# Router logits with stationary weights, a three-pair ring and another order of a fused attention and expert kernel

### What does this kernel compute?

```python
xn = layernorm(x)                                  # x: 4 x 2048 x 256, f32
h = layernorm(xn) * norm_w + norm_b
q, k, v = split(h @ qkv_w.T + qkv_b)
o = ((q @ k.T) / sqrt(256)) @ v                    # no softmax
attn = xn + o @ proj_w.T + proj_b
score = softmax(xn @ Wg + bg)                      # 16 experts
gate, idx = max(score), argmax(score)
pos = rank of the token among the tokens of its expert
keep = pos < 512                                   # capacity of an expert
y = relu(xn[slot] @ W1[e] + b1[e]) @ W2[e] + b2[e] # 512 tokens of each expert
out = x + attn + where(keep, y[idx, pos] * gate, 0)
```

### What does the change do?

The router product is turned round: the 32 columns of the weights (high and low part) are the stationary operand, and four tiles of turned z, 512 columns, stream past. Its result, 32 x 512, is copied to SBUF by ScalarE and turned back by four transposes. The ring of z has three pairs. All logits use one bank, the streamed product and the prefix sums another, so a prefix sum has to be read before the next product that follows it. The weight folding, the chain to M, the routing steps and the prefix sums stand at other places of the engines' orders; in batch 3 `out_pair` comes first and the transposes are two pairs ahead. The second buffer for gathered tokens is cleared by GpSimd after batch 2 is stored, and the records are read back ahead of the first store of batch 2.

```diff
-RING = 4
+RING = 3
...
+PREFIX_BEFORE = {(1, 1): 1, (2, 1): 2, (3, 0): 3, (3, 2): 4, (3, 3): 4}
...
-            store(2, halves[0])
             sp.wait_ge(meta_scattered, NB * J * 16)
             sp.dma_start(rec[:].rearrange("p (e m) -> p e m", e=E),
                          table.rearrange("(e p s) m -> p e (s m)", e=E, s=S)).then_inc(rec_loaded, 16)
+            store(2, halves[0])
...
+            pool.wait_ge(xg_cleared, 1)
+            gather_x(0, 0)
+            pool.wait_ge(o_stored[2], 32)
+            nc.gpsimd.memset(xg[1][:], 0.0).then_inc(xg_cleared, 1)
             pool.wait_ge(xg_cleared, 2)
-            gather_x(0, 0)
             gather_x(1, 1)
...
-                for j in (2 * k, 2 * k + 1):
-                    to = logit_bank(u)[:, (j - j0) * 2 * E:(j - j0 + 1) * 2 * E]
-                    rows = slice(j * P, (j + 1) * P)
-                    for c in range(KC):
-                        mm(to, zT_hi[ZT_OF[b]][:, c, rows], wg2[:, c, :], start=(c == 0), stop=False)
-                        last = mm(to, zT_lo[ZT_OF[b]][:, c, rows], wg2[:, c, :], start=False, stop=(c == KC - 1))
...
+                columns = slice(4 * n * P, (4 * n + 4) * P)
+                for c in range(KC):
+                    mm(lt_ps[0:2 * E, :], wg2[:, c, :], zT_hi[ZT_OF[b]][:, c, columns], start=(c == 0), stop=False)
+                    last = mm(lt_ps[0:2 * E, :], wg2[:, c, :], zT_lo[ZT_OF[b]][:, c, columns], start=False, stop=(c == KC - 1))
+                last.then_inc(lt_done, 1)
+
+            def turn_logits(b, n):
+                u = unit_of(b, n)
+                pe.wait_ge(lt_saved, PAIRS // 2 * b + n + 1)
+                if 4 * n == UNITS[u][1] and u > 0:
+                    pe.wait_ge(logits_read, u)
+                for j in range(4 * n, 4 * n + 4):
+                    last = nc.tensor.transpose(lg_ps[:, j * 2 * E:(j + 1) * 2 * E],
+                                               lgT[:, (j - 4 * n) * P:(j - 4 * n + 1) * P], ident[0:2 * E, 0:2 * E])
...
             for k in range(PAIRS):
-                if k + 1 < PAIRS:
-                    transposes(3, k + 1)
-                gram(3, k)
                 out_pair(0, k)
-                if k > 0:
-                    logits(3, k - 1)
                 if k == 1:
+                    prefix(2, 12)
+                if k == 6:
+                    prefix(3, 14)
+                if k in (2, 4):
+                    logits(3, k // 2 - 1)
+                if k + 1 < PAIRS:
+                    gram(3, k + 1)
+                if k + 2 < PAIRS:
+                    transposes(3, k + 2)
+                if k in (2, 4):
+                    turn_logits(3, k // 2 - 1)
...
                 if k == 5:
-                    prefix(4)
+                    prefix(4, 16)
...
+            def save_lt(b, n):
+                act.wait_ge(lt_done, PAIRS // 2 * b + n + 1)
+                nc.scalar.activation(lgT[:], lt_ps[0:2 * E, :], ACT.Copy).then_inc(lt_saved, 1)
```

More of the change, by code:

```diff
@@ L84, in program @@
         bank = [ctx.enter_context(nc.psum_tensor(f"bank{n}", [P, 512], F32)) for n in range(8)]
-        tr_ps, g_ps, ch_ps, o_ps, lg_ps = bank[0:2], bank[2], bank[3], bank[4:6], bank[6:8]
+        tr_ps, g_ps, ch_ps, o_ps, lt_ps, lg_ps = bank[0:2], bank[2], bank[3], bank[4:6], bank[6], bank[7]
         h_ps, y_ps, xt_ps = bank[0:4], bank[4:6], bank[6:8]
@@ L118, in program @@
         bgb = sb("bgb", [P, E])
+        lgT = sb("lgT", [2 * E, 4 * P])
         b1T = sb("b1T", [P, E * HC])
@@ L204, in program @@
         w2 = sb("w2", [P, HC, C])
-        xg = two("xg", [P, S, C])
+        xg = [sb("xg0", [P, S, C])]
+        relu = [sb("relu0", [P, CAP])]
         split_weights(0)
@@ L215, in program @@
         hT_lo = sb("hT_lo", [P, HC, CAP], F32R)
-        relu = two("relu", [P, CAP])
+        relu.append(sb("relu1", [P, CAP]))
         res = two("res", [P, S, C])
-        sb("unused", [P, S, C])
+        xg.append(sb("xg1", [P, S, C]))
+        sb("unused", [P, 2, C])
         split_weights(1)
-        sb("unused_too", [P, J, C])
         consts_made = sem("consts_made")
@@ L237, in program @@
         fold_ready = sem("fold_ready")
+        wp_turned = sem("wp_turned")
         rows_turned = sem("rows_turned")
         wpT_ready = sem("wpT_ready")
+        b1T_ready = sem("b1T_ready")
         A_done = sem("A_done")
@@ L262, in program @@
         M_lo_ready = sem("M_lo_ready")
+        lt_done = sem("lt_done")
+        lt_saved = sem("lt_saved")
         logits_done = sem("logits_done")
+        logits_read = sem("logits_read")
         shifted_ready = sem("shifted_ready")
@@ L312, in pair_columns, with unit_of @@
             return slice(2 * k * P, (2 * k + 2) * P)
[L314 to L319, removed]
+        def unit_of(b, n):
+            return b if b < NB - 1 else b + n // 2
         def z_pair(b, k):
@@ L609, in gram, with logits @@
                 last.then_inc(z_read, 1)
[L611 to L615, removed]
+            def logits(b, n):
+                if (b, n) == (0, 0):
                     pe.wait_ge(wg_ready, 1)
[L617 to L621, removed]
-                for j in (2 * k, 2 * k + 1):
-                    to = logit_bank(u)[:, (j - j0) * 2 * E:(j - j0 + 1) * 2 * E]
-                    rows = slice(j * P, (j + 1) * P)
-                    for c in range(KC):
-                        mm(to, zT_hi[ZT_OF[b]][:, c, rows], wg2[:, c, :], start=(c == 0), stop=False)
-                        last = mm(to, zT_lo[ZT_OF[b]][:, c, rows], wg2[:, c, :], start=False, stop=(c == KC - 1))
-                if 2 * k + 2 == UNITS[u][2]:
+                else:
+                    pe.wait_ge(lt_saved, PAIRS // 2 * b + n)
+                if PREFIX_BEFORE.get((b, n), 0) > 0:
+                    pe.wait_ge(prefix_read, PREFIX_BEFORE[b, n])
+                pe.wait_ge(zT_lo_ready, pairs_before(b, 2 * n + 2))
+                columns = slice(4 * n * P, (4 * n + 4) * P)
[3 more added lines that the diff above has]
+                last.then_inc(lt_done, 1)
@@ new lines, in turn_logits @@
+            def turn_logits(b, n):
[6 more added lines that the diff above has]
+                                               lgT[:, (j - 4 * n) * P:(j - 4 * n + 1) * P], ident[0:2 * E, 0:2 * E])
+                if 4 * n + 4 == UNITS[u][2]:
@@ L629, in logits, with prefix, turn_wp @@
                     last.then_inc(logits_done, 1)
-            def prefix(u):
+            def prefix(u, groups):
                 pe.wait_ge(count_ready, u + 1)
+                pe.wait_ge(lt_saved, groups)
+                if u > 0:
+                    pe.wait_ge(prefix_read, u)
                 w = UNITS[u][2] - UNITS[u][1]
-                to = logit_bank(u)[:, 0:E]
+                to = lt_ps[:, 0:E]
                 mm(to, tri[:], count[:, w - 1:w * E:w], start=True, stop=False)
                 mm(to, ones[:], total[u][:], start=False, stop=True).then_inc(prefix_done, 1)
-            def turn_rows():
+            def turn_wp():
@@ L644, in turn_rows @@
                     for c in range(KC):
-                        nc.tensor.transpose(ch_ps[:, (oc * KC + c) * P:(oc * KC + c + 1) * P],
-                                            wp[:, c, oc * P:(oc + 1) * P], ident[:])
+                        last = nc.tensor.transpose(ch_ps[:, (oc * KC + c) * P:(oc * KC + c + 1) * P],
+                                                   wp[:, c, oc * P:(oc + 1) * P], ident[:])
+                last.then_inc(wp_turned, 1)
+            def turn_rows():
+                pe.wait_ge(wpT_ready, 1)
                 pe.wait_ge(b1_loaded, 16)
-                nc.tensor.transpose(lg_ps[1][:, 0:P], b1rows, ident[:]).then_inc(rows_turned, 1)
+                nc.tensor.transpose(ch_ps[:, 0:P], b1rows, ident[:]).then_inc(rows_turned, 1)
             def fold_A():
@@ L675, in chain_mirror @@
                 else:
-                    pe.wait_ge(wpT_ready, 1)
+                    pe.wait_ge(b1T_ready, 1)
                 nc.tensor.transpose(ch_ps[:, 0:P], G[b % 2][:, 0, P:C], ident[:]).then_inc(mirror_done, 1)
@@ L722, in _ @@
                 transposes(0, k)
+                if k in (3, 5, 7):
+                    logits(0, k // 2 - 1)
                 gram(0, k)
-                if k >= 2:
-                    logits(0, k - 2)
+                if k in (3, 5, 7):
+                    turn_logits(0, k // 2 - 1)
+                if k == 4:
+                    turn_wp()
                 if k == 6:
@@ L730, in _ @@
                 transposes(1, k)
-                if k < 2:
-                    logits(0, PAIRS - 2 + k)
+                if k % 2 == 1:
+                    logits(*((1, k // 2 - 1) if k > 1 else (0, 3)))
                 gram(1, k)
-                if k >= 2:
-                    logits(1, k - 2)
+                if k % 2 == 1:
+                    turn_logits(*((1, k // 2 - 1) if k > 1 else (0, 3)))
                 if k == 3:
                     chain_mirror(0)
-                if k == 5:
-                    prefix(0)
```

(219 more changed lines are left out.)

### Where does the old version spend its time?

One profiled execution on the slowest core, in us unless ns is written; L12 is line 12 of the kernel. 1 busy time (PEld: TensorE's weight loads), 2 busy tenths in 40 slices (PEclk: granted clock), 3 DMA queues, 4 the chain that ended last, 5 costly groups with the idle time before them and its releaser, 6 DMA issues.

```text
span 570.2 us, 10920 instructions
## 1 busy us (share of the span) xinstructions
PE 538.9 (95%) x3609; PEld 498.6 (87%) x3609; DVE 372.5 (65%) x776; ACT 334.9 (59%) x552; POOL 357.4 (63%) x459
## 2 busy tenths in 40 slices
PE   6899899799996999999999999999999999999992
PEld 5889798799996898998998989989899899898992
DVE  4767879357766467585675766857658577585640
ACT  3566775644462649467485584764946649467450
POOL 3350745737746567786876867767777677786212
PEclk9899799999999899999999999999999999999997
DMA  8900020012657744626446255263561644616101
GB/s 288 335 4 2 2 70 8 1 76 79 221 167 248 249 153 143 229 53 226 162 131 230 75 191 190 89 205 102 171 209 47 216 154 142 223 42 228 37 24 37
DMA packets 41931, 77.76 MB, mean 136 GB/s; under 512 B 9965, under 2 KB 29949, under 8 KB 39986
## 3 DMA queue, kind: packets, MB, share of 16 engines
q1 hardware_dynamic: 30642, 54.10, 27.8%
q0 software_dynamic: 11264, 23.34, 12.9%
HBM read 62.35 MB, written 17.04 MB: 139 GB/s over the span
## 4 chain that ended last, share of the span: by engine, by line
PE 78%; DVE 10%; DMA 3%; issue 3%; ACT 2%; POOL 1%; POOLq 0%; SPq 0%; DVEq 0%; ACTq 0%
PE bank L836 11%; PE bank L837 11%; PE bank L838 11%; PE bank L818 10%; PE bank L819 10%; PE bank L820 10%; PE bank L607 3%; PE bank L803 2%; DVE st L1122 2%; DVE zT_lo L1148 2%; PE bank L596 1%; PE bank L608 1%; PE bank L627 1%; DMA xs<-in_L_attn_x 1%; PE bank L716 1%
## 5 line engine op out<-in xcount | busy, mean ns | idle before, releaser
L959 ACT ACTIVATE relu<-bank,b1T 128x512 f32<-128x512 f32 x128 | 88.3, 690 | 131.7 <-PE bank L820 121.6
L1285 DVE TENSOR_TENSOR hT_lo<-relu,hT_hi 128x512 fp32r<-128x512 f32 x128 | 88.6, 692 | 88.9 <-ACT hT_hi L960 86.9
L836 PE MATMUL bank<-w_hi,hT_hi 128*128 128x256 f32 x512 | 146.1, 285 | 0.0
L837 PE MATMUL bank<-w_lo,hT_hi 128*128 128x256 f32 x512 | 144.9, 283 | 0.0
L838 PE MATMUL bank<-w_hi,hT_lo 128*128 128x256 f32 x512 | 144.9, 283 | 0.0
L818 PE MATMUL bank<-xnT_hi,w_hi 128*128 128x512 f32 x256 | 101.1, 395 | 1.6 <-DVE xnT_lo L1285 1.6
L819 PE MATMUL bank<-xnT_lo,w_hi 128*128 128x512 f32 x256 | 100.7, 394 | 0.0
L820 PE MATMUL bank<-xnT_hi,w_lo 128*128 128x512 f32 x256 | 100.6, 393 | 0.0
L470 POOL DMA_INDIRECT slot_records<-meta,dst x64 | 64.4, 1006 | 56.8 <-DVE meta L1253 38.5
L523 POOL DMA_INDIRECT xg<-in_L_attn_x,idx_x x64 | 88.1, 1377 | 18.4 <-issue 16.4
L837 PEld LDWEIGHTS bank<-w_lo,hT_hi 128*128 128x128 f32 x512 | 98.3, 192 | 0.0
(11 more groups left out here) (148 smaller groups left out, 911.0 us busy)
## 6 DMA issues: line engine op xcount, KB each, us to landing
w<-in_L_ffn_W SPq DMA_DIRECT2D x32, 1024.0 KB, 7.7
out<-xs SPq DMA_DIRECT2D x8, 1024.0 KB, 4.6
xs<-in_L_attn_x SPq DMA_DIRECT2D x7, 1024.0 KB, 9.3
slot_records<-meta,dst POOLq DMA_INDIRECT x64
L<-in_L_ffn_b SPq DMA_DIRECT2D x8, 128.0 KB, 5.6
key<-in_L_ffn_b SPq DMA_DIRECT2D x8, 128.0 KB, 5.6
xg<-in_L_attn_x,idx_x POOLq DMA_INDIRECT x64, 6.2
res<-out,idx_o POOLq DMA_INDIRECT x64, 2.8
```

The costliest lines, as they stand in the source:

```text
L836: mm(y, hT_hi[:, n, rows], w2_hi[q][:, n, :], start=(n == 0), stop=False)
L837: mm(y, hT_hi[:, n, rows], w2_lo[q][:, n, :], start=False, stop=False)
L959: nc.scalar.activation(relu[n % 2][:], h_ps[n % 4][:], ACT.Relu, bias=bias)
L1285: return v.tensor_tensor(lo, value, hi.bitcast(F32), ALU.subtract)
```

### How long did it take before?

| | |
|---|---|
| median of 3 runs (lowest, highest) | 578.24 us (571.93, 579.47) |
| profiled execution, its span | 571.93 us, 570.2 us |
| TensorE busy | 538.9 us, 95% |
| VectorE, ScalarE, GpSimd busy | 372.5, 334.9, 357.4 us |
| TensorE in the chain that ended last | 78% |
| granted clock, mean of the span | 0.978 of full speed |

### What was expected?

Two paths ahead of the experts were taken as the bound: nearly gapless TensorE, and last prefix sum through scatters to gather. Savings of 6.5 and 4.5 us less 2 us of new waits made 9 us: 569 us, between 561 and 576.

### Faster or slower?

Run time stayed within half a per cent, down by 0.4%.

The changed kernel takes 568.7 us (median of 20 runs, 566.13 to 571.47); the kernel before takes 571.51 us in 20 runs beside it. The ratio is 0.996, with a 95% interval of 0.9943 to 0.9977: a gain of 0.4%, about 2.3 us. The 578.24 us shown ahead of the prediction is a median of three runs, two of them disturbed, and the comparison leaves disturbed runs out.

The account below looks back on a forecast made before the run.

Parts of the forecast that it names:

- its sum: Ahead of the experts: 6.5 us from logits plus 4.5 us from waits, against about 2 us of new waits: 9 us earlier.
- The price of the logits: On TensorE, per four tiles: 16 narrow matmuls 1.8 us, turned form 1.4 us; 0.4 us saved sixteen times, 6.5 us.
- TensorE's saving moves the paths behind it: Ahead of the experts: both paths move by what TensorE gains before the last prefix sum, 9 us in all.
- New waits: About 2 us lost to the trip through ScalarE, the bank shared by prefix sums and logits, and the shorter ring.
- The old waits: TensorE's 9.1 us of waits for z and its low part; earlier transposes and folding should remove half, 4.5 us.
- the path that sets the end: Ahead of the experts: last prefix sum, VectorE, eight scatters, records read back, gather; starts when TensorE reaches that prefix sum.

### Why the forecast time was right and its reasons were not

The main cause: the whole gain of 0.4% comes from one line, which issues the read of the routing records ahead of the first store of batch 2. With that line alone in the old kernel the time fell to 566.22 us, ratio 0.9912 (0.9878 to 0.9945). With the whole change except that line it rose to 573.83 us, ratio 1.0047 (1.0032 to 1.0061). The product of the two, 0.9959, is the measured 0.996. The turned router product, the ring and the new order together cost 2.7 us.

- **The forecast time, 569 us, held (568.7 us), and its sum did not.** The sum was 9 us taken from a median of 578.24 us. Over 20 runs the kernel before takes 571.51 us, and 9 us less would have been 562.5 us. The gain was 2.3 us. The time it started from was 6.7 us too high and its gain 6.7 us too large, and the two errors cancelled: that the forecast time came out was luck.
- **The price of the logits was right.** Forecast were 1.8 us for 16 narrow matmuls, 1.4 us for the turned product and its transposes, 6.5 us saved in all. The turned product took 0.95 us and its transposes 0.4 us, and TensorE's busy time ahead of the first `out_pair` fell by 5.5 us, for 12 of the 16 groups.
- **The step that failed is that TensorE's saving moves the paths behind it.** The forecast had TensorE go through these stages nearly without a gap (it was busy for 86 of the first 98 us), so that all it gains would bring the last prefix sum forward. With 5.5 us less work it idled 5.5 us more. The first `out_pair`, the product of the turned z with the matrix M, began at 98.26 instead of 98.42 us, and the last prefix sum at 150.28 instead of 149.69 us, in an execution whose first statistics came 1.2 us sooner. What releases `out_pair` is a chain across engines in their written orders: product for M, roots on ScalarE, scaling and the sum for M on VectorE, rounding of M on ScalarE. The change put a copy of logits into ScalarE's order ahead of the roots. The copy waited 2.42 us for TensorE, VectorE idled 4.50 us for the roots, and the stretch from the product for M to `out_pair` grew from 4.81 to 6.91 us. With the roots and the rounding moved ahead of that copy it was 5.40 us, and the time 566.09 us, ratio 0.9923 (0.9898 to 0.9948), against 0.996 (0.9943 to 0.9977); the two intervals just overlap.
- **New waits were forecast at 2 us and were 9.1 us on TensorE, for ScalarE's copy alone.** The old waits, for z and for its low part, were to fall by 4.5 us. Those for z fell from 4.9 to 2.2 us, but those for the low part did not fall (4.2 + 0.8 us before, 4.2 + 1.5 us after): 2.0 us in all. The Trainium skill says in "TensorEngine Tiling (Array Packing)", "PSUM Bottleneck", that tiling speeds up TensorE but not the emptying of PSUM, whose copy may become the bottleneck. The turned product is no tiling, and the trace agrees in part: twelve copies of 0.57 to 0.59 us made ScalarE 6.2 us busier ahead of the first `out_pair`, but it was busy for only 67 of those 98 us. The place of a copy in ScalarE's order cost time: with one copy moved, the time fell though TensorE's waits for the copies stayed at 9.1 us.
- **The turned product by itself is a loss.** With 16 narrow matmuls per four tiles in the new order, without copy and transposes, the time was 566.32 us, ratio 0.9917 (0.9894 to 0.9941), against 0.996 with it: it costs 2.4 us. At equal mean granted clock it is about 1.5 us, an estimate from a straight line through the kept runs of all kernels. The one copy ahead of the roots is the part of the cause that an experiment shows; the other waits for the copy were not taken apart. The narrow form with the new order and the old kernel with only the read moved (0.9912) are equal within their intervals, so ring and order by themselves give nothing that was measured.
- **The forecast left out the order of the store and the read.** It named the way from the last scatter to the gathered tokens as the path that sets the end, and took its length as given. The last scatter began at 162.74 us before and 162.80 us after, but the read of the records was issued at 167.32 us before and 164.91 us after. Before, a 1 MB store was issued at 163.17 us, between the two. The Trainium skill says in "DMA: Bandwidth & Descriptors", "Issuing engines are not separate DMA queues", that transfers from different issuing engines run on the same 16 DMA engines and interleave. The trace agrees: the time from the last scatter's start to the read's issue, which waits for the scatters to land, was 4.58 us with the store under way and 2.11 us without. The records came back 2.66 us earlier, and TensorE's wait of 2.9 us for the first tokens, after which its granted clock had been 0.50 for 5 us, was gone.
- **What stays open.** When the transposes read the copy of the group before, so that TensorE has no wait for a copy but tokens are routed by other logits, the time was 564.45 us, ratio 0.9886 (0.985 to 0.9921), while the first `out_pair` still began at 98.17 us. Its gain lies behind that, where TensorE's waits for the low part of z were 2.1 instead of 4.2 us; the rest was not separated.

### What carries over to other kernels?

Before counting a saving on a busy engine, follow the chain that releases its next stage across the engines: a busy share of 88% (86.24 of 98.3 us) still left all 5.5 us of the saving to be idled away. A step added to an in-order engine also delays what stands behind it by its own wait, so it belongs behind the steps that others wait for. A large store whose end nobody needs yet should be issued behind a small transfer that the next stage waits for; this single line was worth 0.9% here.

### What did the runs show of the hardware?

The wait of TensorE for the first tokens cost about twice its length, an estimate from 2.9 us of wait and 2.5 us lost at half clock. After 2.9 us of it and 1.6 us of a second wait, the granted clock was 0.50 from 185 to 190 us, which is 1.2 GHz, and products of 512 columns started 0.43 us apart. With the first wait gone and the second as long as before, the clock stayed at 1.00 (2.4 GHz) and they started 0.24 us apart. The times of one kernel's runs go with their mean granted clock: 566.13 us at 0.988, 571.47 us at 0.975. A store of 1 MB delayed the landing of a scatter by about 2.5 us when it was issued right behind it (0.43 us after its start). When it was issued 1.0 us ahead of the small read instead, the read came back after 4.7 us and not after 3.0 us.
